# Finishing a row block of layer 2 on three engines over two blocks, and the last Q/K chains placed by a table

## The chip, the cores and the metric

One core of one Trainium2 chip runs the kernel. The metric is the time of one launch on the device in microseconds (us). The two layers, the adjacency mask between them and the output stay inside the one launch.

## The reference

N = 4096 nodes, 128 features. Cut to what matters:

```python
# layer 1: graph attention with a rank-one score and a LeakyReLU, elu, residual, layer norm
e   = leaky_relu(f1[:, None] + f2[None, :], 0.2) + 0.5 * cv[:, None]
h   = softmax(where(adj > 0, e, -9e15), axis=1) @ (x @ W)
x   = layernorm(x + elu(h))
# layer 2: cosine attention over the same adjacency, residual, layer norm
Qn, Kn = cos_normalize(x @ Wq.T), cos_normalize(x @ Wk.T)
prop = softmax(where(adj > 0, Kn @ Qn.T, -9e15), axis=1) @ x
prop = mask * prop + (1 - mask) * x          # mask: the row has a neighbour
out  = layernorm(x + 0.5 * prop + 0.5 * x)
```

## The kernel before

Rows are worked in 8 blocks of 512 (`ROWS`; `NB` = 8). Within a block the 4096 columns are walked in 16 units of 256 (`UN` = 16; `u` is the unit). Both layers build a transposed tile of 128 columns by 512 rows, twice per unit, and sum it over columns on TensorE. The program of each engine is written out by hand, with semaphores between them; nothing is scheduled by a planner.

**Layer 1** (`run_block`, `unit` at L748, `sums` at L880). Per unit TensorE transposes the adjacency tile (L876) and adds an earlier unit's product (L893, fp32, three units behind); ScalarE makes the row factors (L625); VectorE makes the weights (L756); GpSimd stores the adjacency as bytes (L580). Between the units of block `b` run the chain of block `b-1` (`fin_dve_head`, `fin_dve_x1`: elu, residual, layer norm) and the Q/K chain of block `b-2` (`fin_dve_normed`, `fin_act_scale`, `fin_pe_qkt`, `fin_act_high`, `fin_dve_low`): project to Q and K, square, sum (L393), inverse square root seeded by GpSimd (L275), scale, transpose, split into two fp16 parts. A chain is a Python generator; each `yield` ends a step, and `steps(part, n)` issues `n` steps after a unit.

**Layer 2.** Per unit TensorE adds three fp16 products to a PSUM tile that ScalarE has seeded with the mask (`scores`, L1302 to L1304), ScalarE takes the exponential (L1150) and seeds the tile for the unit after next (L494), VectorE rounds it to fp16 (the cast, L1210) and makes the rest term (L1213), and TensorE sums the unit two behind with three products per tile (`sums`, L1312 to L1314). There are two PSUM tiles for scores, so ScalarE's seed for unit `u+2` follows the exponential of unit `u`.

The first two blocks of layer 2 are mixed (`SEQ`, 32 places `p`), since the Q/K chains of the last two row blocks are not finished when layer 2 begins: block 0 units 0 to 11, block 1 units 0 to 7, then the rest of block 0 and of block 1. VectorE takes the pending chain in one generator (`middle`, L1266), three steps after the cast and three after L1213. Where ScalarE and TensorE do their shares is in their functions `rest(p)`.

After the last sum of a block ScalarE copies the result from PSUM (L1158, `copy_out`), TensorE transposes it back to rows (`head`, L1321, into `E0`), and VectorE alone finishes it (`finish`, L1217): the denominator (L1223 to L1229), the product with its inverse (L1233), minus the sum of the other features as the last feature (L1238, L1241), the residual (L1248, L1254), layer norm (`norm`, L352) with an inverse square root of three Newton steps from an integer seed (L319 to L336), and the normalised rows (L380). SyncE stores them. These steps stand two after the cast and two after L1213, from unit 5 of the next block on.

## Time and profile before

| | |
|---|---|
| median of 3 runs | 740.98 us (739.09 to 742.26) |
| the profiled execution | 738.74 us, its span 737.1 us |
| busy, share of the span | TensorE 685.7 us (93%), VectorE 586.4 (80%), ScalarE 502.2 (68%), GpSimd 162.1 (22%) |
| layer 1 | to about 357 us |
| layer 2 | 357.5 us (first score) to 723 us, then the last block's finishing |

A matmul's row in the profile shows its latency; the next one starts earlier, since they are pipelined. A matmul of 512 columns shows 0.38 us and the next one starts 0.22 us after it. A wait that a row of TensorE shows is therefore 0.16 us shorter than the time lost.

### The profile page before, as it was taken

To read this page: it belongs to the slowest core of one execution; us is meant where nothing else is said; L and a number is where in the kernel's file an instruction comes from. 1 tells how busy PE (TensorE), PEld (TensorE's weight loads), DVE (VectorE), ACT (ScalarE), POOL (GpSimd) and SP (SyncE) were. 2 spreads that over 40 slices of the span, in tenths; PEclk is the share of its full clock that TensorE was granted. 3 is DMA by queue.
4 is the path that set the end of the run, shared out by engine and by line. 5 is a ranking of instruction groups with operands and counts; after the bars stand their busy time and mean duration, and the time that the engine had idled before them with its cause. 6 is when DMAs were issued, how large, how long until landed. Compare 5 with 4: busy or idle time off the path is not lost.

```text
span 737.1 us, 14364 instructions
## 1 busy us (share of the span) xinstructions
PE 685.7 (93%) x4926; PEld 486.4 (66%) x4926; DVE 586.4 (80%) x1094; ACT 502.2 (68%) x660; POOL 162.1 (22%) x158
## 2 busy tenths in 40 slices
PE   6899999999999999997769999999999999999992
PEld 6599999999999999997435444444444444444441
DVE  3675868878798878888376779897988979788896
ACT  2673746667657566665558887778788787878860
POOL 0155454454544454544100100000000000000000
PEclk9999999999999999999999999999999999999997
DMA  8558887777786868784100021202111211211000
GB/s 222 197 194 285 287 285 260 261 251 253 260 285 238 286 221 286 250 291 166 60 29 29 0 87 57 72 30 72 57 44 57 71 33 52 72 38 61 0 14 15
DMA packets 39348, 105.53 MB, mean 143 GB/s; under 512 B 6160, under 2 KB 14736, under 8 KB 39312
## 3 DMA queue, kind: packets, MB, share of 16 engines
q1 hardware_dynamic: 39312, 105.08, 41.5%
q8 instruction: 19, 0.31, 0.2%
q14 instruction: 17, 0.14, 0.1%
HBM read 86.20 MB, written 18.87 MB: 143 GB/s over the span
## 4 chain that ended last, share of the span: by engine, by line
PE 60%; DVE 22%; issue 10%; ACT 3%; POOL 2%; DVEq 1%; DMA 1%; SPq 0%; POOLq 0%; ACTq 0%
PE x_banks L893 18%; PE x_banks L1312 6%; PE x_banks L1314 5%; PE x_banks L1313 5%; PE t_banks L1302 5%; PE t_banks L1304 5%; PE t_banks L1303 5%; DVE work L756 4%; PE t_banks L876 4%; DVE work L1213 3%; PE x_banks L286 2%; ACT work L1150 2%; DVE bn L355 2%; POOL norms L275 2%; DVE work L1210 1%
## 5 line engine op out<-in xcount | busy, mean ns | idle before, releaser
L893 PE MATMUL x_banks<-wh,work 128*128 128x129 f32 x2048 | 256.5, 279 | 3.7 <-DVE work L756 2.5
L893 PEld LDWEIGHTS x_banks<-wh,work 128*128 128x128 f32 x2048 | 239.6, 193 | 4.9 <-DVE work L756 3.6
L1150 ACT ACTIVATE work<-t_banks,p_shift 128x1024 f32<-128x1024 f32 x128 | 142.6, 1114 | 73.8 <-PE t_banks L1304 52.5
L580 POOL TENSOR_SCALAR edges_out<-work 128x1024 uint8<-128x1024 int32 x128 | 136.9, 1070 | 192.3 <-DVE work L756 187.4
L1213 DVE TENSOR_TENSOR work<-work 128x1024 f16<-128x1024 f32 x128 | 156.5, 1222 | 4.0 <-DVE y L380 0.9
L494 ACT ACTIVATE t_banks<-stage 128x1024 f32<-128x1024 uint8 x128 | 131.6, 1028 | 5.1 <-PE t_banks L487 0.6
L1210 DVE CAST work<-work 128x1024 f16<-128x1024 f32 x128 | 88.6, 692 | 57.6 <-ACT work L1150 52.0
L1312 PE MATMUL x_banks<-work,v_parts 128*128 128x512 f16 x256 | 97.5, 381 | 20.4 <-DVE work L1213 20.0
L1302 PE MATMUL t_banks<-qk_t 128*128 (+1 forms) x256 | 97.0, 379 | 2.4 <-ACT t_banks L494 2.4
L756 DVE SCALAR_TENSOR_TENSOR work<-ratio_more,t_banks 128x1024 f32<-128x1024 f32 x64 | 77.8, 1219 | 26.7 <-ACT ratio_more L625 15.6
L1314 PE MATMUL x_banks<-work,v_parts 128*128 128x512 f16 x256 | 97.5, 381 | 0.0
L1313 PE MATMUL x_banks<-work,v_parts 128*128 128x512 f16 x256 | 97.3, 380 | 0.0
L1303 PE MATMUL t_banks<-qk_t 128*128 (+1 forms) x256 | 97.0, 379 | 0.0
L1304 PE MATMUL t_banks<-qk_t 128*128 (+1 forms) x256 | 97.0, 379 | 0.0
L756 DVE SCALAR_TENSOR_TENSOR work<-work,t_banks 128x1024 f32<-128x1024 f32 x64 | 77.2, 1214 | 24.9 <-PE t_banks L876 8.0
L625 ACT ACTIVATE ratio_more<-r_rows,col_factors 128x512 f32 (+1 forms) x128 | 84.3, 718 | 6.2 <-DVE work L756 6.2
L625 ACT ACTIVATE work<-r_rows,col_factors 128x512 f32 (+1 forms) x128 | 82.5, 722 | 5.9 <-DVE work L756 4.9
L876 PE MATMUL t_banks<-ident,stage 128*128 128x128 f16 x1024 | 76.4, 219 | 1.8 <-DVE work L756 1.3
L876 PEld LDWEIGHTS t_banks<-ident,stage 128*128 128x128 f16 x1024 | 67.1, 98 | 5.0 <-issue 1.4
L1312 PEld LDWEIGHTS x_banks<-work,v_parts 128*128 128x128 f16 x256 | 25.0, 98 | 59.4 <-DVE work L1213 30.6
L1302 PEld LDWEIGHTS t_banks<-qk_t 128*128 128x128 f16 x256 | 25.1, 98 | 32.1 <-ACT t_banks L494 3.4
L1314 PEld LDWEIGHTS x_banks<-work,v_parts 128*128 128x128 f16 x256 | 25.1, 98 | 30.4 <-issue 0.3
(132 smaller groups left out, 506.7 us busy)
## 6 DMA issues: line engine op xcount, KB each, us to landing
stage<-in_adj_dram SPq DMA_DIRECT2D x32, 2048.0 KB, 8.2
edges_t<-edges_out SPq DMA_DIRECT2D x32, 512.0 KB, 8.8
stage<-edges_t SPq DMA_DIRECT2D x32, 512.0 KB, 3.4
x_rows<-in_x_dram SPq DMA_DIRECT2D x4, 512.0 KB, 6.1
out_dram<-y SPq DMA_DIRECT2D x8, 256.0 KB, 3.9
w_ext<-in_L_gnn_W_dram SPq DMA_DIRECT2D x1, 64.0 KB, 1.8
w_raw<-in_L_gnn_Wq_dram SPq DMA_DIRECT2D x1, 64.0 KB, 2.0
w_raw<-in_L_gnn_Wk_dram SPq DMA_DIRECT2D x1, 64.0 KB, 2.0
```

Source lines behind the costliest of these rows:

```text
L580: pool.tensor_scalar(MK[:, q, i:i + 2 * ROWS], WM[:, u % 4, :].bitcast(i32), MASK_DOWN, 1.0, ALU.mult, ALU.mult).then_inc(mask_ready, 1)
L625: last = nc.scalar.activation(R[u % 4][:, h * ROWS:(h + 1) * ROWS], RB[:, bass.ds(b * ROWS, ROWS)], ACT.Copy, scale=BD[:, 1, jt:jt + 1])
L756: nc.vector.scalar_tensor_tensor(out=WM[:, u % 4, :], in0=R[u % 4], scalar=1.0, in1=AT[:, u % 4, :, :].bitcast(i16).rearrange("p h i -> p ...
L876: last = nc.tensor.transpose(AT[:, u % 4, h, c * P:(c + 1) * P], LOW[:, q % 2, j0:j0 + P], ident16[:, :])
L893: last = nc.tensor.matmul(ACC[:, c, 0:P + 1], WM[:, u % 4, i:i + P], V0[:, jt, :], start=(jt == 0 and c % 2 == 0), stop=(jt == NT - 1), sk ...
L1150: nc.scalar.activation(P32[:, slot, :], T[:, slot, :, :].rearrange("p h i -> p (h i)"), ACT.Exp, scale=1.0 / (QK_SCALE * QK_SCALE), bias=P ...
L1213: nc.vector.tensor_tensor(PL[:, slot, :], P32[:, slot % 2, :], PH[:, slot, :], ALU.subtract)\
L1302: nc.tensor.matmul(s, qhi, khi, start=False, stop=False, skip_group_check=True)
L1303: nc.tensor.matmul(s, qhi, klo, start=False, stop=False, skip_group_check=True)
L1312: nc.tensor.matmul(X[:, k, :], VV[:, 0, jt, :], PH[:, slot, i], start=(jt == 0), stop=False)
L1313: nc.tensor.matmul(X[:, k, :], VV[:, 0, jt, :], PL[:, slot, i], start=False, stop=False)
L1314: last = nc.tensor.matmul(X[:, k, :], VV[:, 1, jt, :], PH[:, slot, i], start=False, stop=(jt == NT - 1))
```

## The change

- `finish` is split. VectorE makes the denominator, its inverse and both row scales; ScalarE (`mixed`) then makes the product (four instructions, `activation` with `accum_out`, which also gives the sum over the features) and the residual's first term (four instructions); VectorE joins them, takes the statistics and hands the variance to GpSimd, which gives the inverse square root's seed; VectorE makes one Newton step and the rows (`finish_rows`) in the first units of the block after, that is two blocks after the rows' own.
- VectorE's steps stand by table: `ROWS_AT` (units 0 to 2) and `FINISH_AT` (units 4 and 9 to 12) give how many go after the cast and how many after the rest term. ScalarE's three shares stand after units 6, 7 and 8. TensorE's `head` is at unit 3, not 4.
- In the 32 mixed places, all steps are placed by table. The Q/K chain of block 6 up to its inverse norms, and the first five steps of block 7's, run ahead of the first unit. Block 1 gives 10 units, not 8, ahead of block 0's last four.
- `fin_dve_normed` has one more `yield`, after the sum of squares. Layer 1 uses this function too.

```diff
+FINISH_GAP = 1
+ROWS_AT = {0: (1, 1), 1: (1, 1), 2: (1, 1)}
+FINISH_AT = {4: (2, 2), 9: (1, 1), 10: (1, 1), 11: (1, 1), 12: (1, 1)}
...
             ch.step(nc.vector.tensor_reduce(NR[:, 0, :], SQ[:, :, :], AX, ALU.add))
+            yield
...
-        SEQ = [(0, u) for u in range(12)] + [(1, u) for u in range(8)] \
-            + [(0, u) for u in range(12, UN)] + [(1, u) for u in range(8, UN)]
+        SEQ = [(0, u) for u in range(12)] + [(1, u) for u in range(10)] \
+            + [(0, u) for u in range(12, UN)] + [(1, u) for u in range(10, UN)]
...
+            def mixed(e, step):
+
+                if step == 0:
+                    act.wait_ge(inv_den, e + 1)
+                    act.sem_inc(y_free, 1)
+                if step < 2:
+                    for c in range(2 * step, 2 * step + 2):
+                        nc.scalar.activation(H[:, c, 0:P - 1], E0[:, c * P:(c + 1) * P - 1], ACT.Copy,
+                                             scale=S4[:, 2, c:c + 1], accum_out=S4[:, 3, c:c + 1])
+                else:
+                    if not (isinstance(e, int) and e == 0):
+                        act.wait_ge(out_done, 16 * e)
+                        act.sem_inc(y_free, 1)
+                    for c in range(SUBS):
+                        last = nc.scalar.activation(Y[:, c, :], XN[:, bass.ds(e * SUBS + c, 1), :]
+                                                    .rearrange("p a f -> p (a f)"), ACT.Copy, scale=S4[:, 1, c:c + 1])
+                    last.then_inc(parts_ready, 1)
...
+                        if at(6) <= u < at(9):
+                            mixed(b - 1, u - at(6))
...
+            with pool.Fori(0, NB) as e:
+                fin_pool_rstd(pool, last_norm, e)
...
-                for c in range(SUBS):
-                    last = nc.vector.tensor_scalar(H[:, c, :], E0[:, c * P:(c + 1) * P], S4[:, 2, c:c + 1], None,
-                                                   ALU.mult)
...
+                oc.step(nc.vector.tensor_scalar(S4[:, 1, :], S4[:, 0, :], 1.0 - KEEP, 1.0 + KEEP, ALU.mult, ALU.add))
                 oc.wait()
...
+                nc.vector.nop().then_inc(inv_den, 1)
+                for _ in range(FINISH_GAP):
+                    yield
+                dve.wait_ge(parts_ready, e + 1)
                 oc.step(nc.vector.tensor_scalar(H[:, :, P - 1], S4[:, 3, :], -1.0, None, ALU.mult))
...
-                yield from norm(dve, oc, None, e)
+                yield from norm_stats(oc)
+                nc.vector.nop().then_inc(last_norm.var_ready, 1)
...
+            def finish_rows(e):
+
+                sc.begin(e)
+                dve.wait_ge(last_norm.rstd_seed, e + 1)
+                yield from newton(sc, RS[:, 0, :], RS[:, 1, :], RS[:, 2, :], 1)
+                yield from norm_rows(sc)
                 nc.vector.nop().then_inc(y_ready, 1)
...
-                    part = finish(b - 1)
+                    rows, part = finish_rows(b - 2), finish(b - 1)
                     for u in range(UN):
-                        unit(b * UN + u, u % 4, False, part, 2 if u >= at(5) else 0)
+                        n, m = (ROWS_AT if u < 4 else FINISH_AT).get(u, (0, 0))
+                        unit(b * UN + u, u % 4, False, rows if u < 4 else part, n, m)
+                        if u == 3:
+                            whole(rows)
```

Line numbers of the program after the change are some 20 to 50 higher: L404 to L411 answer to L393 to L399, L333 to L339 to L330 to L336, L435 to L459 to L423 to L447, L777 to L756, L1260 and L1263 to L1210 and L1213.

**First place: layer 1, VectorE, the units 7 and 8 of a block.** `norms` is the Q/K chain's inverse square root, `h_neg` the chain of the block behind, `work<-ratio_more,t_banks` and `work<-work,t_banks` the units' weights. Before:

```order
L756 SCALAR_TENSOR_TENSOR work<-ratio_more,t_banks 128x1024
L330 TENSOR_TENSOR norms<-norms 128x8
L333 SCALAR_TENSOR_TENSOR norms<-norms 128x8
L447 TENSOR_SCALAR h_neg<-h 128x512
L756 SCALAR_TENSOR_TENSOR work<-work,t_banks 128x1024
L336 SCALAR_TENSOR_TENSOR norms<-norms 128x8
```

Now:

```order
L777 SCALAR_TENSOR_TENSOR work<-ratio_more,t_banks 128x1024
L333 TENSOR_TENSOR norms<-norms 128x8
L459 TENSOR_SCALAR h_neg<-h 128x512
L777 SCALAR_TENSOR_TENSOR work<-work,t_banks 128x1024
L336 SCALAR_TENSOR_TENSOR norms<-norms 128x8
L339 SCALAR_TENSOR_TENSOR norms<-norms 128x8
```

One step of `norms` has moved behind the next weights, so that `h_neg` follows one small instruction, not two. The wait for GpSimd's seed, in front of the first of these steps, has moved from unit 6 to unit 7.

**Second place: VectorE at the start of layer 2.** `CAST work` and `TENSOR_TENSOR work` are a unit's cast and rest term. Before:

```order
L1210 CAST work<-work 128x1024
L393 TENSOR_REDUCE norms<-squares 128x8
L394 SCALAR_TENSOR_TENSOR v_parts<-y,v_parts 128x4x127
L399 TENSOR_SCALAR norms<-norms 128x8
L1213 TENSOR_TENSOR work<-work 128x1024
L1210 CAST work<-work 128x1024
L330 TENSOR_TENSOR norms<-norms 128x8
```

Now:

```order
L404 TENSOR_REDUCE norms<-squares 128x8
L406 SCALAR_TENSOR_TENSOR v_parts<-y,v_parts 128x4x127
L411 TENSOR_SCALAR norms<-norms 128x8
L333 TENSOR_TENSOR norms<-norms 128x8
L336 SCALAR_TENSOR_TENSOR norms<-norms 128x8
L339 SCALAR_TENSOR_TENSOR norms<-norms 128x8
L435 TENSOR_SCALAR small<-out_rows 128x4
L436 TENSOR_TENSOR small<-out_rows,g_rows 128x4
L439 TENSOR_TENSOR small<-small 128x4
L442 RECIPROCAL small<-small 128x4
L445 TENSOR_TENSOR small<-small,g_rows 128x4
L449 TENSOR_SCALAR h<-out_rows,small 128x128 x4
```

These twelve now stand in front of the first cast; before, they stood among the first three units.

**Third place: ScalarE at places 29 to 31 of the mixed part, after the change** (`work<-t_banks` is a unit's exponential, `t_banks<-stage` a seed, the rows between are the finishing of block 0):

```order
L1171 ACTIVATE work<-t_banks,p_shift 128x1024
L515 ACTIVATE t_banks<-stage 128x1024
L1188 ACTIVATE h,small<-x_banks,small 128x127 x4
L1171 ACTIVATE work<-t_banks,p_shift 128x1024
L515 ACTIVATE t_banks<-stage 128x1024
L1195 ACTIVATE y<-x_rows,small 128x128 x4
L1171 ACTIVATE work<-t_banks,p_shift 128x1024
```

Before, ScalarE had only exponentials and seeds here. In the loop over blocks 2 to 7 the same eight instructions stand as two, two and four, after three units.

## Rows read from the trace of the kernel before

**Rows 1.** TensorE's waits, 345 to 460 us: engine, line, releaser, us in total, times, longest

```profile
PE x_banks L1312 <- DVE work L1213: 11.5, 7, 4.4
```

**Rows 2.** TensorE in order: its waits while block 0 is finished

```profile
453.78 0.39 PE L1312 MATMUL x_banks<-work,v_parts 128*128 128x512 f16 x1 [1.48 <-DVE work L1213]
...
462.84 0.39 PE L1312 MATMUL x_banks<-work,v_parts 128*128 128x512 f16 x1 [0.71 <-DVE work L1213]
```

**Rows 3.** 380 to 400 us: busy PE, PEld, DVE, ACT, POOL, granted clock, DMA share, GB/s

```profile
380.00:400.00 20.00, 20.00 (x92) 10.89 (x91) 15.71 (x23) 14.75 (x16) 1.23 (x1) 0.91 0.16 54
```

**Rows 4.** TensorE at full pace, 36 matmuls apart

```profile
384.74 0.38 PE L1312 MATMUL x_banks<-work,v_parts 128*128 128x512 f16 x1
...
392.51 0.38 PE L1312 MATMUL x_banks<-work,v_parts 128*128 128x512 f16 x1
```

**Rows 5.** TensorE: the one wait of a block, twice, and the block's transposes

```profile
485.37 0.39 PE L1312 MATMUL x_banks<-work,v_parts 128*128 128x512 f16 x1 [1.20 <-DVE work L1213]
...
515.37 0.60 PE L1321 MATMUL x_banks<-ident,out_t 128*128 128x128 f32 x4
...
528.82 0.39 PE L1312 MATMUL x_banks<-work,v_parts 128*128 128x512 f16 x1 [1.20 <-DVE work L1213]
```

**Rows 6.** VectorE: two casts back to back, and a rest term in steady state

```profile
495.80 0.68 DVE L1210 CAST work<-work 128x1024 f16<-128x1024 f32 x1
...
497.66 0.69 DVE L1210 CAST work<-work 128x1024 f16<-128x1024 f32 x1
...
511.06 1.23 DVE L1213 TENSOR_TENSOR work<-work 128x1024 f16<-128x1024 f32 x1
```

**Rows 7.** ScalarE: exponential and seed of that unit; an eightfold scale

```profile
509.10 1.11 ACT L1150 ACTIVATE work<-t_banks,p_shift 128x1024 f32<-128x1024 f32 x1 [0.42 <-PE t_banks L1304]
510.24 1.03 ACT L494 ACTIVATE t_banks<-stage 128x1024 f32<-128x1024 uint8 x1
...
370.17 2.16 ACT L255 ACTIVATE qk_rows<-x_banks,norms 128x128 f32<-128x128 f32 x8
```

**Rows 8.** VectorE while it finishes block 1

```profile
475.00 0.69 DVE L1210 CAST work<-work 128x1024 f16<-128x1024 f32 x1 [1.07 <-ACT work L1150]
...
482.96 0.87 DVE L355 BATCH_NORM_STATS2 bn<-y 128x6 f32<-128x128 f32 x4
...
485.65 0.69 DVE L1210 CAST work<-work 128x1024 f16<-128x1024 f32 x1
```

**Rows 9.** TensorE's one wait in a block of layer 1

```profile
296.47 0.71 PE L893 MATMUL x_banks<-wh,work 128*128 128x129 f32 x4 [0.42 <-DVE work L756]
```

**Rows 10.** VectorE and GpSimd in the same block of layer 1

```profile
281.23 1.65 POOL L275 TENSOR_TENSOR norms<-norms,minus_half 128x8 f32<-128x8 f32 x1
283.00 1.01 DVE L433 TENSOR_TENSOR small<-small,g_rows 128x4 f32<-128x4 f32 x1 [1.24 <-POOL norms L275]
287.44 1.30 DVE L447 TENSOR_SCALAR h_neg<-h 128x512 f32<-128x512 f32 x1
...
372.31 0.42 DVE L447 TENSOR_SCALAR h_neg<-h 128x512 f32<-128x512 f32 x1
287.42 1.05 POOL L580 TENSOR_SCALAR edges_out<-work 128x1024 uint8<-128x1024 int32 x1 [3.41 <-DVE work L756]
```

**Rows 11.** From the last squares to the first cast of layer 2

```profile
352.16 1.02 ACT L247 ACTIVATE squares<-x_banks 128x1024 f32<-128x1024 f32 x1 [0.70 <-PE x_banks L286]
...
360.25 0.69 DVE L1210 CAST work<-work 128x1024 f16<-128x1024 f32 x1 [11.66 <-ACT work L1150]
```

**Rows 12.** VectorE after the last sum; a fourfold seed on GpSimd

```profile
728.34 0.69 DVE L1254 SCALAR_TENSOR_TENSOR y<-h,y 128x512 f32<-128x512 f32 x1
...
731.00 0.17 DVE L319 TENSOR_SCALAR rstd<-rstd 128x4 int32<-128x4 int32 x1
...
733.17 1.12 DVE L380 TENSOR_SCALAR y<-y,mean_var,rstd 128x128 f32<-128x128 f32 x4
337.98 1.02 POOL L269 TENSOR_TENSOR rstd<-rstd,minus_half 128x4 f32<-128x4 f32 x1
```

More of the change, by code:

```diff
@@ L352, in norm, with norm_stats @@
         def norm(dve, ch, f, e):
+            yield from norm_stats(ch)
+            if f is fin:
+                yield from seeded_rsqrt(dve, ch, RS[:, 0, :], RS[:, 1, :], RS[:, 2, :], f.var_ready, f.rstd_seed, e)
+            else:
+                yield from rsqrt(ch, RS[:, 0, :], RS[:, 1, :], RS[:, 2, :])
+            yield from norm_rows(ch)
+        def norm_stats(ch):
             for c in range(SUBS):
@@ L374, in norm, with norm_rows @@
             ch.wait()
-            if f is fin:
-                yield from seeded_rsqrt(dve, ch, RS[:, 0, :], RS[:, 1, :], RS[:, 2, :], f.var_ready, f.rstd_seed, e)
-            else:
-                yield from rsqrt(ch, RS[:, 0, :], RS[:, 1, :], RS[:, 2, :])
+        def norm_rows(ch):
             for c in range(SUBS):
@@ L1195, in attention_act @@
             copy_out(NB - 1, 1, NB * UN)
+            for step in range(3):
+                mixed(NB - 1, step)
         def attention_pool(pool):
@@ L1200, in attention_pool, with unit @@
             fin_pool_norms(pool, fin, NB - 1)
+            with pool.Fori(0, NB) as e:
+                fin_pool_rstd(pool, last_norm, e)
         def attention_dve(dve):
-            oc = Chain(dve, out_chain, 9 + NORM_STEPS)
-            def unit(g, slot, first, part, n):
+            oc, sc = Chain(dve, out_chain, 11), Chain(dve, rows_chain, 4)
+            def unit(g, slot, first, part, n, m):
                 dve.wait_ge(exp_done, g + 1)
@@ L1214, in unit @@
                     .then_inc(split_done, 1)
-                steps(part, n)
+                steps(part, m)
             def finish(e):
@@ L1231, in finish @@
                 oc.wait()
-                for c in range(SUBS):
-                    last = nc.vector.tensor_scalar(H[:, c, :], E0[:, c * P:(c + 1) * P], S4[:, 2, c:c + 1], None,
-                                                   ALU.mult)
-                oc.step(last)
-                yield
+                oc.step(nc.vector.tensor_scalar(S4[:, 1, :], S4[:, 0, :], 1.0 - KEEP, 1.0 + KEEP, ALU.mult, ALU.add))
                 oc.wait()
-                oc.step(nc.vector.tensor_reduce(S4[:, 3, :], H[:, :, 0:P - 1], AX, ALU.add))
-                yield
-                oc.wait()
+                nc.vector.nop().then_inc(inv_den, 1)
+                for _ in range(FINISH_GAP):
+                    yield
+                dve.wait_ge(parts_ready, e + 1)
                 oc.step(nc.vector.tensor_scalar(H[:, :, P - 1], S4[:, 3, :], -1.0, None, ALU.mult))
-                oc.step(nc.vector.tensor_scalar(S4[:, 1, :], S4[:, 0, :], 1.0 - KEEP, 1.0 + KEEP, ALU.mult, ALU.add))
-                yield
-                oc.wait()
-                if not (isinstance(e, int) and e == 0):
-                    dve.wait_ge(out_done, 16 * e)
-                for c in range(SUBS):
-                    last = nc.vector.tensor_scalar(Y[:, c, :], XN[:, bass.ds(e * SUBS + c, 1), :]
-                                                   .rearrange("p a f -> p (a f)"), S4[:, 1, c:c + 1], None, ALU.mult)
-                oc.step(last)
                 yield
@@ L1276, in attention_dve @@
-            part = iter(())
-            dve.wait_ge(mask_ready, NB * UN)
-            for p in range(2 * UN):
-                if p in rest:
-                    whole(part)
-                    part = rest[p]
-                unit(p, p % 4, p < 4, part, 3)
-            whole(part)
+            dve.wait_ge(mask_ready, NB * UN)
+            whole(fin_dve_normed(dve, fin, NB - 2, qc))
+            head = fin_dve_head(dve, NB - 1, hc)
+            steps(head, 5)
+            x1, low, normed = fin_dve_x1(dve, fin, NB - 1, xc), fin_dve_low(dve, fin, NB - 2), \
+                fin_dve_normed(dve, fin, NB - 1, qc)
@@ new lines, in attention_dve @@
+            low_last, done = fin_dve_low(dve, fin, NB - 1), finish(0)
+            rest = {0: (head, 1, 0), 1: (head, 1, 1), 2: (x1, 1, 1), 3: (x1, 1, 0), 4: (x1, 1, 1), 5: (low, 1, 1),
+                    6: (x1, 1, 2), 7: (x1, 1, 2), 8: (x1, 1, 2), 9: (x1, 1, 1), 10: (x1, 9, 9),
+                    14: (normed, 1, 1), 15: (normed, 1, 2), 16: (normed, 1, 2), 17: (normed, 2, 2), 18: (normed, 9, 9),
+                    21: (low_last, 1, 1), 29: (done, 2, 2), 31: (done, 0, 2)}
+            for p in range(2 * UN):
+                part, n, m = rest.get(p, (iter(()), 0, 0))
+                unit(p, p % 4, p < 4, part, n, m)
@@ L1285, in attention_dve @@
+            whole(done)
             with dve.Fori(1, NB // 2) as bb:
```

57 lines of the change are left out of this document (31 added, 26 removed).

## The prediction

> **What bounds the kernel now.** I read the busy shares by slices first (TensorE 9 tenths or more nearly everywhere), then the waits in front of TensorE, then the engines in order of time around each wait. TensorE bounds both layers. At full pace 36 matmuls start in 7.77 us, 0.2158 us each [rows 4], so a unit of layer 2 (12 matmuls) takes 2.59 us. What can be won is the time in which TensorE waits. A wait shown costs 0.16 us more than its row says (0.38 us shown of a matmul, less 0.22). I sort the waits by place.
>
> *Start of layer 2.* Seven waits of the sums for VectorE's rest term come to 11.5 us, the longest 4.4 [rows 1]. The last of them, 1.48 [rows 2], belongs to block 0's finishing; the six others cost 10.0 + 6 x 0.16 = 11.0 us. After the longest, the stretch 380 to 400 us has a granted clock of 0.91, that is, part of it at 1.2 GHz [rows 3]: 20 us x 0.09 = 1.8 us. Together 12.8 us.
>
> *Finishing block 0*: 1.48 + 0.71 + 2 x 0.16 = 2.5 us [rows 2].
>
> *The loop over blocks 2 to 7*: a block takes 528.82 - 485.37 = 43.45 us [rows 5]; 16 units take 41.44, the four transposes 0.60 - 0.16 = 0.44, which leaves 1.57 us, 1.36 of it the wait shown. VectorE causes it: its unit takes 1.86 us back to back [rows 6], so it has 0.73 us to spare in each, but in three units it takes 485.65 - 475.00 = 10.65 us [rows 8], 5.1 more than 3 x 1.86. It may fall behind by some 1.8 us: a steady rest term ends at 511.06 + 1.23 = 512.29 [rows 6], and TensorE starts that unit's sums at 509.10 + 2 x 2.59 - 0.42 + 0.22 = 514.1 (the exponential two units on, less its lag behind the scores; [rows 7]). 3 x 0.73 + 1.8 = 4.0 is 1.1 short of 5.1.
>
> *Layer 1*: one wait of 0.42 us in each of the blocks 2 to 7, 0.58 lost [rows 9].
>
> **The change part by part.**
>
> *A. Layer 1, the added yield.* In unit 6 VectorE waited 1.24 us for GpSimd's seed, and the small step behind it took 1.01 us instead of 0.2, beside GpSimd's byte store [rows 10]. In unit 7 `h_neg` started 0.02 us after the next store and took 1.30 us; the same instruction takes 0.42 without a store beside it [rows 10]. The wait now stands a unit later, when the seed is long there, and `h_neg` starts one small step (0.2 us) earlier, ahead of the store. Gain in VectorE's time before unit 10's weights: 0.9 + 0.2 for `h_neg`, and 0 to 1.1 for the wait (0 if the step behind it is held up by GpSimd's seed, 1.65 us long, instead). The wait of TensorE at 296.47 is for these weights and needs 0.58. What it could cost: the inverse norms are ready about a unit later (some 2.5 us); ScalarE's eight scales follow them, and its factors for unit 11 then come just in time; TensorE's transposes of the scaled rows come three units after them, so that is covered. -0.58 x 6 = **-3.5 us**; bounds -3.5 and 0.
>
> The Trainium skill ("SBUF — State Buffer", on which operations take the port pair shared by VectorE and GpSimd) says that whoever issues first gets the pair for its whole instruction and the other fully blocks. By that rule too the order at `h_neg` decides, and it gives the same 0.9 us; but if GpSimd's store were to win again in another place, the rule would take the gain back, which is the first rival below.
>
> *B. Start of layer 2.* VectorE stands idle 11.66 us in front of the first cast [rows 11]. Moved there: the sum of squares, its `v_parts` and the norms (1.13 + 0.6 + 0.2, three small steps 0.6), the first four steps of block 7's chain (0.8) and a product of 0.9: 4.2 us, and the wait for GpSimd's seed. Chain: squares end 353.2 [rows 11], +1.9, seed +1.65 and handovers 0.3, +0.6, +1.7 = 359.4, ahead of the cast at 360.25. Hidden. What stays (products, `h_neg`, residual, statistics, low parts, rows: 1.05 + 0.35 + 1.2 + 0.8 + 1.2 + 1.14 + 0.5 + 1.1, 7.3 us) is spread over 11 units with 0.73 each and a margin of 1.8. ScalarE, which waits 0.42 us a unit [rows 7], gets 2.16 + 0.6 + 1.0 in four units, with a margin of 1.5 (seed ends at 511.27, its scores start at 514.28 - 0.42 - 5 x 0.22 = 512.8). So nothing long can build up, and the clock doesn't fall. I leave 0.6 us at the first sum (the product of 1.1 us still stands between cast and rest term), 1.2 for small collisions, and 1.3 at place 18: there ScalarE waits for the inverse norms until VectorE's rest term of place 17 is out, 3.3 us after that exponential's start, does 2.1 us of scales, and so is 5.4 - 2.6 = 2.8 us late against its margin of 1.5. 3.1 us are left of 12.8: **-9.7 us**; bounds -12 and -7.
>
> *C. Finishing block 0.* Here ScalarE's product stands right after VectorE's steps, at places 29 and 30. Count from the exponential of place 29. Cast 1.2, two small steps, rest term, two small steps: inverse ready at 3.7. ScalarE, free at 2.2, waits, takes 1.0 for four products (2.16 for eight, [rows 7]) and begins the next exponential at 4.8 instead of 2.6, 2.2 late: 0.7 lost. The residual's four (1.0) make it later by 1.0 less 0.42: 0.6 lost. VectorE then has 0.2 + 0.7 + 0.9 + 1.0 = 2.8 us in one piece behind place 31's rest term [rows 8, 12], and behind the next cast it waits for GpSimd's seed, which it has just asked for (1.02 plus handovers, less the cast: 0.8): 3.6 us, and it came 2.8 - 1.3 late: 3.6 + 1.5 - 0.73 - 1.8 = 2.6 lost. 3.9 against 2.5: **+1.4 us**; bounds 0 and +3.
>
> *D. The loop.* VectorE now has 0.8 us at unit 4, then 0.9, 1.2, 0.5, 0.2 at units 9 to 12, and 0.2, 0.4, 1.3 at units 0 to 2. The worst three in a row are 2.6 against 2.2 + 1.8. ScalarE has 0.5, 0.5 and 1.0 after units 6 to 8 (the eightfold row again), 0.8 late at unit 9 against 1.5. This lateness reaches VectorE at unit 10, where cast and statistics stand ahead of the rest term: 0.7 + 0.7 = 1.4 of 1.8. So it fits with 0.4 us to spare, and the 1.57 us go: **-9.4 us**. GpSimd's seed has from unit 12 to the next block's unit 0, 7.8 us; the store from unit 2 to ScalarE's `y` at unit 8, 15 us. Both hidden. Bounds -9.4 and -6.
>
> *E. The tail.* Eleven small steps from 731.00 to 733.17 [rows 12] become a seed of 1.02, handovers of 0.3 and three steps of 0.6: -0.25. ScalarE's eight (2.16) and two handovers are about what VectorE took for the same: **-0.3 us**; bounds -0.8 and +1.
>
> *The sum in `accum_out`* is an operation that the trace doesn't show. From below 0, from above a second instruction of the eightfold row's spacing, 0.26 us each. I take 0.1, nearer to nothing, since it is one instruction in the program's order: in C and E 0.4 each, in D it uses up the 0.4 to spare: **+0.8**.
>
> Sum: -3.5 - 9.7 + 1.4 - 9.4 - 0.3 + 0.8 = -20.7 us. From the profiled execution, 738.74, that is 718.0 (span 716.4); it ran 2.2 us under the median of the runs, to which I apply the same sum: 740.98 - 20.7 = **720.3 us**. A change within 0.5% (3.7 us) could not be told from none.
>
> **The rivals.**
>
> 1. *Layer 1 gains nothing* (GpSimd's stores meet another of VectorE's steps, or ScalarE's later scales delay a factor). For it: ScalarE's margin at unit 11 is thin. Against: 1.1 us are won where 0.58 are wanted. 723.8 us. Chance 0.15.
> 2. *The accumulating products cost 0.26 us more each.* C and E 1.0 each, D 4 x 0.26 - 0.4 = 0.6 x 6: 5.6 instead of 0.8, 725.1 us. Chance 0.13.
> 3. *Better*: B leaves 1 us, C nothing more than before: 720.3 - 2.1 - 1.4 = 716.8. Chance 0.08.
> 4. *Slower*: ScalarE is no engine for these eight instructions. Place: after units 6 to 8 in each block; price x us above the row's 0.27 for each: per block 8x less 0.4, in C and E 8x each, 64x - 2.4 in all. It outweighs the 21.5 us of the rest from x = 0.37, an instruction every 0.64 us. At three times VectorE's own row for four scaled tiles (1.12, [rows 12]), 0.84 apart, x = 0.57: 64x - 2.4 = 34 us against 21.5, 753.5 us. Against it stands the eightfold scale, the same kind of instruction from PSUM with a scale per partition, 2.16 us. Chance 0.02. The Trainium skill ("ScalarE: Activation LUTs", Rules for kernel authors) says to use VectorE, not ScalarE, for multiplications, as up to about three times faster in bf16; the trace disagrees for these fp32 rows of 128.
>
> **How the numbers follow.** The forecast (718 to 723.5) has 0.60, rivals 1 to 4 0.38, and 0.02 is left for no change, where a wait that I don't see takes all of it. The range takes in rivals 1 to 3 and both together only in part: **716.3 to 726.5 us**. Faster by over 0.5%: 0.96; within 0.5%: 0.02; slower: 0.02.
>
> **What would show it.** A: in layer 1 no wait of L914 (the sums) for VectorE inside a block, blocks 39.7 us apart instead of 40.2, `h_neg` at 0.42 us. B: no wait over 1.5 us between the first scores and the next 60 us, granted clock 1.00 there. C: VectorE waiting about 0.8 us for GpSimd's `rstd`, and some 4 us of waits between places 30 and 34. D: blocks 41.9 us apart. E: 13 us from the last transposes to the end. The forecast is wrong if the row of the new L1188 spaces its instructions by more than 0.4 us, if casts wait for ScalarE late in each block, or if layer 1's blocks stay at 40.2 us or grow.

## The result, and the profile of the changed kernel

| | before | changed |
|---|---|---|
| median of the runs, us | 740.04 (738.81 to 742.26, 4 runs) | 715.68 (714.61 to 716.12, 4 runs) |
| ratio of the times | | 0.9665, 95% interval 0.9637 to 0.9694 |
| profiled execution, us (span) | 738.74 (737.1) | 714.61 (713.0) |

The change makes the kernel 24.4 us faster. The prediction had 720.3 us with a range from 716.3: right in sign, 4.6 us too cautious, and the result lies 0.6 us below the range. Between the two profiled executions the sum of -20.7 us stands against -24.1, so 3.4 us lie in the traces, part of them in the sum's terms and part in TensorE's clock (table below); the rest lies in the medians (I had added 2.2 us for the median of before, and the later median of before lies 1.3 above its profiled execution, that of the changed kernel 1.1 above its own). One of the twelve executions of experiment 1 took 900.99 us at a granted clock of 0.75; all ratios are of the others.

The page, busy time (share of the span) and number of instructions, and the chain that ended last:

```profile
PE 680.2 (95%) x4926; PEld 486.4 (68%) x4926; DVE 555.3 (78%) x958; ACT 519.6 (73%) x756; POOL 174.7 (25%) x166
PE 90%; ACT 4%; DVE 3%; DMA 1%; issue 1%; SPq 0%; POOL 0%; DVEq 0%; ACTq 0%; POOLq 0%
```

TensorE still bounds it. The lines have moved: the sums of layer 1 are L914 (before L893), block x's transposes L283 (L280), the scores L1349 to L1351 (L1302 to L1304), the sums of layer 2 L1359 to L1361 (L1312 to L1314), the transposes ahead of the finishing L1368 (L1321), cast and rest term L1260 and L1263 (L1210, L1213), ScalarE's new instructions L1188 and L1195.

TensorE in order of time, as in [rows 2] (start, duration, in brackets the wait before it and what ended it); first the start of layer 2, then block 0's finishing, then the transposes of two blocks of the loop and of the last:

```profile
356.88 0.39 PE L1349 MATMUL t_banks<-qk_t 128*128 128x512 f16 x1 [0.97 <-ACT t_banks L515]
358.82 0.38 PE L1359 MATMUL x_banks<-work,v_parts 128*128 128x512 f16 x1 [0.47 <-DVE work L1263]
368.27 0.39 PE L1359 MATMUL x_banks<-work,v_parts 128*128 128x512 f16 x1 [0.34 <-DVE work L1263]
...
441.54 0.39 PE L1349 MATMUL t_banks<-qk_t 128*128 x1 [0.99 <-ACT t_banks L515]
444.70 0.39 PE L1349 MATMUL t_banks<-qk_t 128*128 x1 [0.40 <-ACT t_banks L515]
450.95 0.38 PE L1359 MATMUL x_banks<-work,v_parts 128*128 128x512 f16 x1 [2.19 <-DVE work L1263]
...
622.34 0.60 PE L1368 MATMUL x_banks<-ident,out_t 128*128 128x128 f32 x4
664.21 0.60 PE L1368 MATMUL x_banks<-ident,out_t 128*128 128x128 f32 x4
700.04 0.66 PE L1368 MATMUL x_banks<-ident,out_t 128*128 128x128 f32 x4 [0.73 <-ACT out_t L1179]
```

Of the long waits of [rows 1] two short ones for VectorE are left at the start of layer 2; the one for ScalarE at 356.88 was there before too. Block 0's finishing, with the waits of [rows 2] before, now has three, the longest 2.19. Blocks of the loop are 664.21 - 622.34 = 41.87 us apart, before 43.45 [rows 5]. From the last transposes to the end it is 12.9 us, before 13.1.

Granted clock by stretches, as in [rows 3] (engines' busy time, then the clock, 1.00 is 2.4 GHz and 0.50 is 1.2):

```profile
340.00:342.00 2.00, 0.51 (x3) 0.51 (x4) 2.00 (x3) 0.00 (x0) 1.04 (x1) 0.86 0.01 4
342.00:344.00 2.00, 2.00 (x11) 2.00 (x10) 0.56 (x1) 1.36 (x3) 1.04 (x1) 0.50 0.01 4
344.00:346.00 2.00, 2.00 (x13) 1.83 (x13) 0.00 (x0) 0.28 (x2) 0.00 (x0) 0.79 0.65 260
360.00:380.00 20.00, 19.66 (x95) 8.89 (x94) 18.68 (x35) 18.28 (x19) 1.54 (x1) 1.00 0.17 54
380.00:400.00 20.00, 20.00 (x96) 10.06 (x95) 15.32 (x21) 17.01 (x18) 0.42 (x1) 1.00 0.08 27
```

The stretch 380 to 400 is at full clock now (0.91 before). The clock falls in another place instead: at the end of layer 1, behind a wait of 2.57 us. Before, there was a wait of 3.30 us at that place and no fall.

Layer 1: x's transposes of two blocks and of the last, `h_neg` on VectorE, and the first weights of the kernel:

```profile
264.17 0.60 PE L283 MATMUL x_banks<-ident,y 128*128 128x128 f32 x4
303.75 0.60 PE L283 MATMUL x_banks<-ident,y 128*128 128x128 f32 x4
341.49 1.11 PE L283 MATMUL x_banks<-ident,y 128*128 128x128 f32 x4 [2.57 <-DVE qk_t L424]
...
282.95 0.42 DVE L459 TENSOR_SCALAR h_neg<-h 128x512 f32<-128x512 f32 x1
...
30.87 1.22 DVE L777 SCALAR_TENSOR_TENSOR work<-work,t_banks 128x1024 f32<-128x1024 f32 x1 [5.41 <-ACT work L646]
```

Blocks are 39.58 us apart (before 268.14 to 308.38: 40.24), and `h_neg` has its 0.42 us. The last row is a surprise: in before's trace the same instruction, behind the same ones, started at 32.32.

The whole of the span, step by step ("lost" is what TensorE's starts lie apart beyond the pace of [rows 4]):

| | predicted | between the traces | from |
|---|---|---|---|
| the first 105 us | 0 | -1.34 | block 0's transposes at 107.17 and 105.83 |
| A, blocks 2 to 7 | -3.5 | -3.96 | 6 x (39.58 - 40.24) |
| the wait at layer 1's end | 0 | -0.73 | 3.30 to 2.57 |
| the clock behind it | 0 | +1.66 | transposes to first scores 10.00 to 11.66 |
| B | -9.7 | -11.26 | 12.68 lost, now 1.42 |
| C with its 0.4 | +1.8 | +1.12 | 2.93 lost, now 4.05 |
| D | -9.4 | -9.4 | 6 x (41.88 - 43.45) |
| E with its 0.4 | +0.1 | -0.2 | 13.1 to 12.9 |
| sum | -20.7 | -24.1 | |

The clock's fall in B cost about 1.7 us of the 12.7. B leaves out the first wait for ScalarE (0.97 us shown), which both kernels have.

### The profile page after: what moved, and what is told of

Same layout as the page of the kernel before. It is cut to its first block, busy times and chain, and to the rows that moved or that the text cites. A ratio compares the mean times of both kernels' runs of the same rounds, so it can differ in the third digit from the quotient of the medians.

```text
span 713.0 us, 14346 instructions
## 1 busy us (share of the span) xinstructions
PE 680.2 (95%) x4926; PEld 486.4 (68%) x4926; DVE 555.3 (78%) x958; ACT 519.6 (73%) x756; POOL 174.7 (25%) x166
## 4 chain that ended last, share of the span: by engine, by line
PE 90%; ACT 4%; DVE 3%; DMA 1%; issue 1%; SPq 0%; POOL 0%; DVEq 0%; ACTq 0%; POOLq 0%
PE x_banks L914 33%; PE t_banks L897 8%; PE x_banks L1359 7%; PE t_banks L1349 7%; PE t_banks L1351 7%; PE x_banks L1361 7%; PE x_banks L1360 7%; PE t_banks L1350 7%; PE x_banks L289 2%; DMA x_rows<-in_x_dram 1%; ACT work L1171 1%; DVE work L1263 1%; PE t_banks L850 1%; PE x_banks L298 1%; PE x_banks L283 1%
## 5 line engine op out<-in xcount | busy, mean ns | idle before, releaser
L914 PE MATMUL x_banks<-wh,work 128*128 128x129 f32 x2048 | 257.3, 280 | 1.2 <-ACT r_rows L631 1.2
L914 PEld LDWEIGHTS x_banks<-wh,work 128*128 128x128 f32 x2048 | 241.0, 194 | 1.4 <-ACT r_rows L631 1.3
L1263 DVE TENSOR_TENSOR work<-work 128x1024 f16<-128x1024 f32 x128 | 156.5, 1222 | 2.9
L1260 DVE CAST work<-work 128x1024 f16<-128x1024 f32 x128 | 88.5, 691 | 65.8 <-ACT work L1171 62.4
L777 DVE SCALAR_TENSOR_TENSOR work<-ratio_more,t_banks 128x1024 f32<-128x1024 f32 x64 | 77.8, 1218 | 30.4 <-ACT ratio_more L646 19.2
L1349 PE MATMUL t_banks<-qk_t 128*128 (+1 forms) x256 | 97.1, 379 | 3.8 <-ACT t_banks L515 3.8
L1359 PE MATMUL x_banks<-work,v_parts 128*128 128x512 f16 x256 | 97.0, 379 | 3.7 <-DVE work L1263 3.7
L272 POOL TENSOR_TENSOR rstd<-rstd,minus_half 128x4 f32<-128x4 f32 x16 | 21.8, 1364 | 316.6 <-DVEq L1296 293.3
L1351 PE MATMUL t_banks<-qk_t 128*128 (+1 forms) x256 | 97.0, 379 | 0.0
L1361 PE MATMUL x_banks<-work,v_parts 128*128 128x512 f16 x256 | 97.0, 379 | 0.0
L777 DVE SCALAR_TENSOR_TENSOR work<-work,t_banks 128x1024 f32<-128x1024 f32 x64 | 77.2, 1214 | 25.1 <-PE t_banks L897 8.1
L1359 PEld LDWEIGHTS x_banks<-work,v_parts 128*128 128x128 f16 x256 | 25.0, 98 | 35.7 <-issue 3.6
L1349 PEld LDWEIGHTS t_banks<-qk_t 128*128 128x128 f16 x256 | 25.0, 98 | 34.7 <-ACT t_banks L515 4.8
```

The lines of the kernel that those rows point to most:

```text
L777: nc.vector.scalar_tensor_tensor(out=WM[:, u % 4, :], in0=R[u % 4], scalar=1.0, in1=AT[:, u % 4, :, :].bitcast(i16).rearrange("p h i -> p ...
L914: last = nc.tensor.matmul(ACC[:, c, 0:P + 1], WM[:, u % 4, i:i + P], V0[:, jt, :], start=(jt == 0 and c % 2 == 0), stop=(jt == NT - 1), sk ...
L1263: nc.vector.tensor_tensor(PL[:, slot, :], P32[:, slot % 2, :], PH[:, slot, :], ALU.subtract)\
L1349: nc.tensor.matmul(s, qhi, khi, start=False, stop=False, skip_group_check=True)
L1351: last = nc.tensor.matmul(s, qlo, khi, start=False, stop=False, skip_group_check=True)
L1359: nc.tensor.matmul(X[:, k, :], VV[:, 0, jt, :], PH[:, slot, i], start=(jt == 0), stop=False)
```

## The experiments

Each ratio is to the kernel before, run beside the experiment: its median was 738.64 us for experiments 1 to 4, 740.45 for 5 to 7 and 739.26 for 8. Medians of experiments run at different times are therefore compared by their ratios. What TensorE loses at a place is read from one trace of each kernel.

**1. The yield alone.** Kernel before, and in layer 1 only:

```diff
             ch.step(nc.vector.tensor_reduce(NR[:, 0, :], SQ[:, :, :], AX, ALU.add))
+            if not isinstance(e, int):
+                yield
```

> The kernel before with the added yield alone, in layer 1 alone (layer 2's start, finishing and tail as before). Theory: the blocks 2 to 7 of layer 1 become 0.66 us shorter each, as the two traces show them (40.24 to 39.58), so about -4.0 us, 736 us, and no wait of the sums for VectorE is left inside a block. Rival 1, the prediction's own size: 0.58 a block, -3.5 us, 736.5. Rival 2: the gain of layer 1 needs something else of the change; then 740 and blocks of 40.2. What the two theories don't explain is 1.4 us that the changed kernel's trace is ahead of the other's already at its first weights (30.87 against 32.32 us), where both run the same instructions: if it is chance of one execution, the first weights of this kernel start anywhere between.

735.91 us, ratio 0.9951 (0.9931 to 0.9970). The time rules out rival 2, but theory and rival 1 (-4.0 and -3.5 us) both lie within its interval; the trace tells them apart, for the theory. TensorE at the same two blocks:

```profile
303.51 0.60 PE L280 MATMUL x_banks<-ident,y 128*128 128x128 f32 x4
341.26 1.11 PE L280 MATMUL x_banks<-ident,y 128*128 128x128 f32 x4 [2.58 <-DVE qk_t L414]
```

263.93 to 303.51 is 39.58 us, and from 110 to 345 us the wait of 2.58 is TensorE's only one. So the yield explains the -0.66 a block and the shorter last wait (2.58 against 3.30 us), with nothing else of the change there. I had reckoned a wait of 0.42 as 0.58; around it the matmuls before and behind also start 0.03 to 0.05 us later, which makes 0.66. The first weights start at 30.68.

**2. The places at the start of layer 2 alone.** Changed kernel, with the old `finish` on VectorE everywhere and no yield in layer 1:

```diff
-                    21: (low_last, 1, 1), 29: (done, 2, 2), 31: (done, 0, 2)}
+                    21: (low_last, 1, 1), 29: (done, 3, 3), 30: (done, 3, 3), 31: (done, 3, 3)}
...
-                if p == 30:
-                    mixed(0, 0)
-                    mixed(0, 1)
-                if p == 31:
-                    mixed(0, 2)
```

> The changed kernel's places at the start of layer 2 (the steps ahead of the first cast, the table, the Q/K chains on the three engines, ten units of block 1 ahead of block 0's last four), but the old finishing on VectorE alone everywhere (three steps at each of four spots from place 29 on for block 0), and no added yield in layer 1. Theory: the start of layer 2 alone is worth 11.3 us (12.7 lost before, 1.4 now), block 0's finishing with the old steps costs 2 to 3.5 us against 2.5, the loop keeps its 43.45 us a block: -10 to -11.5 us, 729 us. Rival, the prediction's term: -9.7 us or less, 730.5 or more, with a wait at place 18 or a granted clock under 1.00 after it.

729.73 us, ratio 0.9873 (0.9842 to 0.9903). All waits of TensorE from 355 to 440 us, in total, times and longest:

```profile
PE t_banks L1339 <- ACT t_banks L516: 2.5, 2, 1.6
PE x_banks L1349 <- DVE work L1253: 0.8, 2, 0.5
```

VectorE ends 0.8 us of waits where it ended 10.0 before [rows 1]; TensorE loses 1.4 us, as in the changed kernel. B therefore comes from the placement alone and owes nothing to layer 1 or to the new finishing. Block 0's finishing loses 5.06 us here, above my 2 to 3.5: ten units of block 1 go first, so finishing starts two places later and VectorE's old chain runs on into the loop's first units; no run tests this reason by itself. With the split finishing it is 4.05 us.

**3. The new finishing alone.** Kernel before with `finish` and `finish_rows`, `mixed` and GpSimd's loop; start of layer 2 and layer 1 as before.

```diff
-                    part = finish(b - 1)
+                    rows, part = finish_rows(b - 2), finish(b - 1)
```

> The kernel before with the new finishing alone (VectorE, ScalarE and GpSimd share it, over two blocks, in the loop, for block 0 and in the tail), the start of layer 2 and layer 1 as before. Theory: loop -9.4 us (blocks 41.9 us apart), tail -0.1, block 0's finishing +1.2: -8.3 us, 731.7 us. Rival: the accumulating products cost the loop something that the earlier start hides in the changed kernel: blocks over 42.2 us, 734 or more.

731.54 us, ratio 0.9903 (0.9871 to 0.9935), as the theory had it (731.7).

```profile
512.83 0.60 PE L1372 MATMUL x_banks<-ident,out_t 128*128 128x128 f32 x4
554.71 0.60 PE L1372 MATMUL x_banks<-ident,out_t 128*128 128x128 f32 x4
```

41.88 us a block, and no wait of TensorE from 475 to 700 us: D is the split alone, 1.57 x 6. Block 0's finishing loses 4.05 us, to 0.01 the changed kernel's number. The accumulating products cost the loop nothing.

**4. Block 0's finishing placed earlier.** Changed kernel, one line of the table:

```diff
-                    21: (low_last, 1, 1), 29: (done, 2, 2), 31: (done, 0, 2)}
+                    21: (low_last, 1, 1), 28: (done, 0, 4), 30: (done, 0, 2), 31: (done, 0, 2)}
```

> The changed kernel with block 0's finishing placed otherwise in VectorE's table alone: its four small steps behind place 28's rest term (before: two behind place 29's cast, two behind its rest term), the residual's two steps behind place 30's rest term, two steps of the statistics behind place 31's cast... the remainder behind place 31. ScalarE's places are unchanged. Theory: the 4.05 us that TensorE loses around places 30 to 34 come from ScalarE waiting 1.5 us for the inverse, and from VectorE's 2.8 us in one piece behind place 31; with the inverse 2.6 us earlier ScalarE doesn't wait, and the residual falls into VectorE's idle time ahead of cast 31: 1.0 to 1.5 us lost instead of 4.05, 713 us. Rival: the loss is ScalarE's 2.6 us of products and rows in itself, wherever VectorE stands: 715 or more, the waits for ScalarE stay.

(The statistics stand behind place 31's rest term, as in the changed kernel.)

712.45 us, ratio 0.9643 (0.9613 to 0.9673). ScalarE, and then TensorE's only wait from 430 to 460 us:

```profile
434.33 1.03 ACT L515 ACTIVATE t_banks<-stage 128x1024 f32<-128x1024 uint8 x1
435.30 0.35 ACT L1188 ACTIVATE h<-x_banks,small 128x127 f32<-128x127 f32 x1
```

```profile
PE x_banks L1359 <- DVE work L1263: 1.3, 1, 1.3
```

ScalarE's product follows its seed without a wait (1.53 us in the changed kernel), TensorE loses 0.10 + 1.42 = 1.5 instead of 4.05 us. The table moved two things: the inverse, without which ScalarE stood still, and the residual's two steps, which no longer lie behind place 31. So C was a matter of where VectorE's steps stand, not of the 2.6 us of work that ScalarE got; the rival falls. That rests on the traces: the ratio's interval overlaps that of the changed kernel (0.9637 to 0.9694).

The profiled executions differ by more, 713.0 against 709.5 us of span, and the other 1.0 is TensorE's clock early in layer 1, in instructions that both kernels have. From 32 to 36 us, changed kernel and then this one:

```profile
32.00:36.00 4.00, 2.60 (x18) 2.46 (x19) 4.00 (x5) 4.00 (x8) 3.28 (x2) 0.78 0.99 357
```

```profile
32.00:36.00 4.00, 2.61 (x25) 2.46 (x26) 4.00 (x5) 4.00 (x8) 3.29 (x2) 1.00 0.99 353
```

Ten of the eleven traces have a fall between 33 and 41 us, this one has none, and its first block's transposes come at 104.83 us instead of 105.83.

**5. The inverse norms behind the rest term.** Changed kernel, one entry; this is the order on which the prediction's 1.3 us at place 18 was reckoned:

```diff
-                    14: (normed, 1, 1), 15: (normed, 1, 2), 16: (normed, 1, 2), 17: (normed, 2, 2), 18: (normed, 9, 9),
+                    14: (normed, 1, 1), 15: (normed, 1, 2), 16: (normed, 1, 2), 17: (normed, 0, 4), 18: (normed, 9, 9),
```

> The changed kernel with one entry of VectorE's table altered: the two steps of the inverse norms that stand between place 17's cast and its rest term come behind the rest term with the other two. That is the order on which the prediction's 1.3 us at place 18 was reckoned (ScalarE waits for the inverse norms until the rest term of place 17 is out). Theory: the prediction's sum was right for that order and wrong about which order the table makes; here ScalarE waits 1 to 1.5 us in front of the eight scales and TensorE loses about 1.3 us near place 18 to 20, where it lost 0 to 0.1. 717 us. Rival: the lateness is absorbed all the same (ScalarE's margin is larger than 1.5 us); then no wait of TensorE, 715.7 us, and the prediction's margin was the error.

715.31 us, ratio 0.9673 (0.9642 to 0.9703). First place 17 of the changed kernel, VectorE and ScalarE:

```profile
402.87 1.03 ACT L515 ACTIVATE t_banks<-stage 128x1024 f32<-128x1024 uint8 x1
403.94 2.17 ACT L258 ACTIVATE qk_rows<-x_banks,norms 128x128 f32<-128x128 f32 x8
...
403.48 0.16 DVE L336 SCALAR_TENSOR_TENSOR norms<-norms 128x8 f32<-128x8 f32 x1
403.68 0.17 DVE L339 SCALAR_TENSOR_TENSOR norms<-norms 128x8 f32<-128x8 f32 x1
403.76 1.22 DVE L1263 TENSOR_TENSOR work<-work 128x1024 f16<-128x1024 f32 x1
```

The norms are out at 403.85, ahead of the rest term, and ScalarE goes from its seed to the scales with nothing between. In the experiment (ScalarE, then TensorE):

```profile
400.06 1.11 ACT L1171 ACTIVATE work<-t_banks,p_shift 128x1024 f32<-128x1024 f32 x1 [0.42 <-PE t_banks L1351]
401.20 1.03 ACT L515 ACTIVATE t_banks<-stage 128x1024 f32<-128x1024 uint8 x1
403.52 2.17 ACT L258 ACTIVATE qk_rows<-x_banks,norms 128x128 f32<-128x128 f32 x8 [1.30 <-DVEq L418]
405.54 1.16 ACT L1171 ACTIVATE work<-t_banks,p_shift 128x1024 f32<-128x1024 f32 x1
...
406.33 1.04 PE L298 MATMUL x_banks<-ident,qk_rows 128*128 128x128 f32 x8
407.82 0.39 PE L1349 MATMUL t_banks<-qk_t 128*128 128x512 f16 x1 [0.45 <-ACT t_banks L515]
```

ScalarE waits 1.30 us, and its exponential is 405.54 - 400.06 - 2.59 = 2.89 us late: both as the prediction reckoned for this order (2.8). TensorE loses only 0.62 of it (407.82 - 406.33 - 8 x 0.109), where I had 2.8 - 1.5 = 1.3. Its eight transposes L298 stand in front of just these scores and take 0.87 us, which adds to the margin: 2.89 - 1.5 - 0.87 = 0.5. So the 1.3 failed twice: the table puts the two steps ahead of the rest term (worth 0.6 here), and TensorE's own step was left out of the margin (0.7). Both my theory and the rival held by half. The time shows none of it: 715.31 us against 715.68, with intervals that overlap.

**6. ScalarE's share twice over in the loop.** Changed kernel; each of the eight instructions of `mixed` is preceded by a copy of itself that writes a tile which layer 2 no longer uses:

```diff
                 if step < 2:
                     for c in range(2 * step, 2 * step + 2):
+                        if more:
+                            nc.scalar.activation(SQ[:, c, 0:P - 1], E0[:, c * P:(c + 1) * P - 1], ACT.Copy,
+                                                 scale=S4[:, 2, c:c + 1], accum_out=NR[:, 0, c:c + 1])
```

> The changed kernel; in the loop ScalarE carries out each of the eight instructions of the finishing a second time, into tiles that layer 2 no longer uses (so 16 instructions in each of the blocks 2 to 7, none more for block 0 and the tail). It prices rival 4 and the 0.4 us to spare of term D. Theory (the prediction's): each extra microsecond beyond 0.4 of a block is lost: the extra is 4 x 0.34 + 4 x 0.30 = 2.6 us, so 2.2 us x 6 = 13 us more, 729 us, blocks about 44.1 us apart, waits of TensorE near units 9 to 11. Rival: ScalarE's own waits (0.42 us in each unit) take up more of it than the prediction let them, and VectorE has room: 1 us a block or less, under 722 us.

730.37 us, ratio 0.9863 (0.9835 to 0.9891). TensorE in one block (the same rows repeat in all six), and the transposes of two blocks:

```profile
473.48 0.39 PE L1356 MATMUL t_banks<-qk_t 128*128 x1 [0.17 <-ACT t_banks L515]
477.90 0.39 PE L1356 MATMUL t_banks<-qk_t 128*128 x1 [1.66 <-ACT t_banks L515]
...
457.16 0.60 PE L1375 MATMUL x_banks<-ident,out_t 128*128 128x128 f32 x4
501.37 0.60 PE L1375 MATMUL x_banks<-ident,out_t 128*128 128x128 f32 x4
```

44.21 - 41.88 = 2.33 us a block for 2.5 us more work (0.68, 0.68 and 1.16 by the spacing of ScalarE's rows). If past the spare time every microsecond is paid, the loop has 0.2 us to spare, a little less than my 0.4; a single amount of extra work can't show the spare time and the price beyond it apart. The experiment's rival (1 us a block or less) falls. Rival 4's pricing of the prediction fits; only its price never came.

**7. Sums ahead of a waiting transpose** (with the table of experiment 4). TensorE's last instructions of layer 1:

```diff
+            sums(NB - 1, UN - 3, False)
             pe.wait_ge(fin.qk_done, NB - 1)
             fin_pe_x1t(pe, fin, NB - 2)
-            sums(NB - 1, UN - 3, False)
+            sums(NB - 1, UN - 2, False)
             pe.wait_ge(w_ready, NB * UN - 2)
             prime(0).then_inc(primed, 1)
             fin_pe_qk(pe, fin, NB - 2)
-            sums(NB - 1, UN - 2, False)
             sums(NB - 1, UN - 1, False)
```

> The changed kernel with the earlier steps of block 0's finishing (as in early_steps) and TensorE's last instructions of layer 1 in another order: the sums of unit 13 stand ahead of the transposes of block 6's x, which wait for VectorE, and those of unit 14 right behind them. Theory: the wait of 2.57 us shrinks to 0.8 (the sums take 1.8), and with TensorE idle for so short a time the granted clock doesn't fall to half behind it, which cost 1.6 us in every trace with a fall: 3.3 us less than early_steps, 709 us. Rival 1: the clock falls all the same: 1.7 us less, 711. Rival 2: the wait moves on to ScalarE's chain into layer 2 (x's copy, squares, norms), and the first scores start no earlier: 712.5.

711.09 us, ratio 0.9601 (0.9581 to 0.9620).

```profile
341.38 0.66 PE L283 MATMUL x_banks<-ident,y 128*128 128x128 f32 x4 [0.78 <-DVE qk_t L424]
341.87 1.95 PE L914 MATMUL x_banks<-wh,work 128*128 128x129 f32 x16
```

The wait is 0.78 us and the clock stays up: the 16 sums take their 1.95 us. From block 0's transposes to the first scores it is 243.95 us against 247.38 in experiment 4: -3.4, the 3.3 of the theory: 1.8 of it the shorter wait, 1.6 the clock. The time alone, 711.09 us, would speak for rival 1 (711) rather than for the theory (709); only the trace, which has no fall, speaks against that rival. Some of the gain comes back one step on: VectorE isn't ready for the first sums of layer 2, and TensorE loses 1.64 us there in one place instead of 1.41 in several.

**8. The changed kernel once more, and one step moved in experiment 7's kernel.** The first has no edit. The second:

```diff
-            rest = {0: (head, 1, 0), 1: (head, 1, 1), 2: (x1, 1, 1), 3: (x1, 1, 0), 4: (x1, 1, 1), 5: (low, 1, 1),
+            rest = {0: (head, 0, 1), 1: (head, 1, 1), 2: (x1, 1, 1), 3: (x1, 1, 0), 4: (x1, 1, 1), 5: (low, 1, 1),
```

> The changed kernel as it is, once more, for its time beside head_behind on the same chip and for a further trace of the two places at which TensorE's pace differed between traces of the same instructions: the first transposes (x four, 1.11 or 0.66 us, and the first weights of layer 1 at 32.5 or 30.8 us) and the end of layer 1 (0.5 or 1.0 granted behind the 2.57 us of wait). If both are chance, either may come out the other way than in the first trace of this kernel; span 711.3 to 714.5 us, time 715.5.

> sums_first with one more entry of VectorE's table altered: the 1.13 us step of block 7's rows that stands between place 0's cast and its rest term comes behind the rest term, where VectorE waited 0.26 us for ScalarE. Theory: the first sums of layer 2 start 1.1 us earlier (1.64 us lost there becomes 0.5), nothing else moves: 710.0 us against 711.1. Rival: the cast of place 1 and the small steps behind it come later by as much, and the loss turns up in the sums of places 1 to 3: no difference.

716.12 us, ratio 0.9686 (0.9659 to 0.9714), and 709.23 us, ratio 0.9589 (0.9560 to 0.9617). Waits of TensorE in the second from 345 to 380 us:

```profile
PE t_banks L1349 <- ACT t_banks L515: 2.6, 2, 1.6
PE x_banks L1359 <- DVE work L1263: 0.8, 2, 0.5
```

The first sums lose 0.62 us instead of 1.64, but four small losses behind them (0.07, 0.13, 0.09, 0.50) are back: 1.41 in all, 0.2 won. That is the rival. The medians of experiments 7 and 8 aren't told apart (their intervals overlap), so the 0.2 is the trace's alone. Both beat the changed kernel, by some 5 and 7 us; the second ran beside it, 709.23 against 716.12.

The repeated kernel started its first weights at 30.91 and its clock fell at the end of layer 1, as in the first trace. Its span of 714.7 us lies just above the 711.3 to 714.5 that I had expected, and 1.7 above the first trace's, for a fall that the first trace lacked, behind the same 2.2 us of wait in block 0's finishing:

```profile
448.00:452.00 4.00, 1.80 (x8) 0.55 (x7) 3.35 (x10) 1.93 (x2) 1.01 (x1) 0.87 0.00 0
452.00:456.00 4.00, 4.00 (x15) 1.56 (x14) 3.77 (x8) 2.24 (x4) 0.00 (x0) 0.70 0.04 13
```

## Why the prediction was right, and where it failed

- **What bounds the kernel**: right. What the change won are waits of TensorE that are gone, and some 1.7 us of the clock that had fallen behind the longest of them.
- **D** was right in mechanism and size (experiments 3 and 6): 41.88 us a block, no wait, accumulation free, hardly anything to spare. The accumulating product costs 0.09 us more than a plain one (below), 0.36 a block, and it fits, as I had taken it to (the prediction took 0.1).
- **B is the step that failed.** "1.3 at place 18" was reckoned for an order that the table doesn't make and without TensorE's own transposes; the trace has nothing there and even the wrong order costs 0.62 (experiment 5). "1.2 for small collisions" measured 0.8, "0.6 at the first sum" 0.63. Left are 1.4 us instead of 3.1, a gain of 11.3 us instead of 9.7: too small by 1.6, though within B's own bounds. The mechanism was right: placement alone does it (experiment 2).
- **A** was right in mechanism (experiment 1), and 1.2 us too small: 0.66 a block rather than 0.58, and the same earliness of VectorE shortens the wait in front of the last transposes by 0.73, of which I had seen nothing, since I looked only at waits inside the blocks. With it A is -4.7 us, outside its own bounds of -3.5 and 0: I had priced TensorE's wait in the blocks and given nothing for what an earlier VectorE does behind them. The wait for GpSimd's seed was worth more than its 0 to 1.1: the 1.24 us are gone and the small step behind takes 0.15 instead of 1.01, though the product L449, now beside a byte store, takes 1.65 instead of 0.87. That `h_neg` runs in 0.42 us when it starts 0.2 us ahead of GpSimd's store (282.95 against 283.15; the store then takes 1.12 us, 1.05 before) agrees with the rule on the shared port pair of the Trainium skill ("SBUF — State Buffer") that the prediction had cited.
- **C**: forecast 3.9 lost and 0.4 for the sums, measured 4.05. The shape differs: VectorE hardly waited for GpSimd's seed, ScalarE waited 1.5 us for the inverse as reckoned.
- **E**: -0.2 against +0.1. GpSimd's seed costs the tail 1.28 us of VectorE's wait, and the shared work pays for it.
- **Not in the sum**: -1.34 us in the first 105 us and +1.66 at the end of layer 1, both TensorE's pace. That they nearly cancel is luck: the second trace of the same kernel has a further fall of the clock, worth 1.6 us.
- **The range** let only B and C come out better together (rival 3, 716.8). A and B both did, and the added 2.2 us for the median was 1 too many; the result lies 0.6 us below it. That distance is no larger than the scatter of the kernel's own runs (714.61 to 716.12; repeated, it had a median of 716.12, 0.2 below the range); the 1.6 us of B and the 1.2 of A are not, since experiments 1, 2 and 5 show them by themselves.

## What to carry to other kernels

A placement is priced from the order as written: list the steps between two big instructions before saying who waits for whom, and put the bound engine's own small steps into the margin of what follows them. When an engine becomes earlier, look at every later place where it was waited for, those at the ends of loops too. Once the bound engine has no wait inside the loop, what is left are the seams between stages: there, one reordered line was worth 3.4 us between the traces, half of it the clock, and a table entry 2.5.
